# Softmax weights and values split into two parts and multiplied in three passes, with some of the softmax weights rounded by a second exponential

### What is the reference?

```python
def attention(latents, context, Wq, Wk, Wv, Wo):           # B=2, q_len=256, D=512, CTX=512
    hidden = jnp.concatenate([context, latents], axis=1)   # 768 keys
    q = (latents @ Wq.T).reshape(b, q_len, 16, 96)
    k = (hidden @ Wk.T).reshape(b, s_len, 4, 96)
    v = (hidden @ Wv.T).reshape(b, s_len, 4, 96)
    ...
    scores = jnp.einsum('bkgqd,bksd->bkgqs', q, k) * scale
    attn = softmax(scores, axis=-1)
    out = jnp.einsum('bkgqs,bksd->bkgqd', attn, v)
    return out.reshape(b, q_len, 16 * 96) @ Wo.T

def ffn(x, ...):                                           # the weights come as NF4 codes and scales
    Wg, Wu, Wd = dequant_nf4(gate), dequant_nf4(up), dequant_nf4(down)
    return (silu(x @ Wg.T) * (x @ Wu.T)) @ Wd.T            # inner size 1792

x = x + tanh(g_xattn) * attention(layernorm(x), ctx, ...)
x = x + tanh(g_ffn) * ffn(layernorm(x), ...)
```

### What was edited?

The softmax weights and the values are now kept as a high and a low F32R part, and their product is three matmuls per tile of 128 keys in place of one F32 matmul. In two chunks of three ScalarE takes the exponential twice from PSUM, once into a F32 tile and once into the F32R tile (the high part); in the third GpSimd copies the F32 tile into the F32R tile. VectorE subtracts for the low part. The ring of softmax weights has 3 places instead of 4, and the ring of query weights 3 instead of 4. Values leave the projections by a ScalarE copy and a VectorE subtraction instead of one VectorE copy. 64 bend steps lie in the attention positions instead of 80, and 36 behind them instead of 20. The last three dequantized tiles are written straight to the place from which they are split, with no way through HBM. Several buffers move or share memory.

```diff
@@ -21,14 +21,14 @@
...
 NCH = BLOCKS * KC
-RING, LAG = 4, 2
+RING, LAG = 3, 2
 FW = 3 * D
...
 QU = KV * OC
-WQ_RING = 4
+WQ_RING = 3
 
@@ -74,7 +74,7 @@
...
 UNIT_AT = {unit[:2]: u for u, unit in enumerate(UNITS + LEAD_UNITS)}
-HAS_HI = ("k", "kx", "q", "x")
+HAS_HI = ("k", "kx", "v", "vx", "q", "x")
 HI_TO = [sum(unit[0] in HAS_HI for unit in (UNITS + LEAD_UNITS)[:u]) for u in range(NU + 1)]
@@ -98,10 +98,12 @@
...
 
+TWICE = [k % KC < 2 for k in range(NCH)]
+
 COPY_AT, INVERT_AT, NORM_AT = LATE = tuple(KC - 1 + LAG + i for i in (0, 1, 3))
...
 
-WQ_HI, WQ_LO = [[max(Q_AT[q] - lead, 0) if q in Q_AT else None for q in range(NQ)] for lead in (4, 3)]
+WQ_HI, WQ_LO = [[max(Q_AT[q] - lead, 0) if q in Q_AT else None for q in range(NQ)] for lead in (3, 2)]
 
@@ -117,7 +119,9 @@
...
 UNIT_STEPS = {u: 1 for u in range(NU - 13, NU - 1)}
-ATT_STEPS = [2, 1, 2] * 16 + [1] * AHEAD + [2] * 7
+ATT_STEPS = [1, 1, 2] * 16 + [1] * 4 + [2] * 8 + [4] + [3] * 4
+
+DIRECT = MT - 3
 
@@ -138,9 +142,12 @@
...
 
-WF_LOAD = [max(DONE_AT[m] + 4, NCH // B + LAG + 1 if m < 2 else NCH - 1 if m < 4 else NCH if m < AHEAD else
-               NCH + LAST_OF[m - AHEAD] + 2) for m in range(MT)]
-WF_SPLIT = [at + 2 if m >= AHEAD else NCH + m - 2 if m >= 2 else NCH - 8 + 3 * m for m, at in enumerate(WF_LOAD)]
+
+WF_LOAD = [max(DONE_AT[m] + 4, NCH // B + LAG + 1 if m < 3 else NCH if m < AHEAD else NCH + LAST_OF[m - AHEAD] + 2)
+           for m in range(DIRECT)]
+WF_SPLIT = [at + (1 if at >= NCH + 2 * AHEAD else 2) if m >= AHEAD else NCH + m - 2 if m >= 3 else NCH - 8 + 3 * m
+            for m, at in enumerate(WF_LOAD)]
+WF_SPLIT += [max(DONE_AT[m] + 1, WF_SPLIT[-1] + 1 + m - DIRECT) for m in range(DIRECT, MT)]
 
...
@@ -190,6 +197,11 @@
...
 
+        sg = sb(raw, "sg", [P, 2, ROWS], F32)
+        hid = sb(raw, "hid", [P, ROWS], F32)
+        hT = [sb(raw, f"hT_{s}", [P, 2, ROWS], F32R) for s in ("hi", "lo")]
+        raw.close()
+
 
@@ -197,7 +209,7 @@
...
             kT[b] = [sb(att_kv, f"kT_{s}_{b}", [HD + 1, KV, KEYS], F32R) for s in ("hi", "lo")]
-            v[b] = sb(att_kv, f"v_{b}", [P, KT, KV, HD + 1], F32)
+            v[b] = [sb(att_kv, f"v_{s}_{b}", [P, KT, KV, n], F32R) for s, n in (("hi", HD + 1), ("lo", HD))]
 
@@ -207,19 +219,22 @@
...
 
-        prob = sb(att, "prob", [P, RING, 2, 512], F32)
+
+        raw = ExitStack()
+        prob_raw = sb(raw, "prob_raw", [P, RING, 2, 2, 512], F32)
+        raw.close()
+        prob = sb(att, "prob", [P, RING, 2, 2, 512], F32R)
         oS = sb(att, "oS", [HD + 1, 2, 512], F32)
         rB = sb(att, "rB", [HD, 2, 512], F32)
-        oP = sb(att, "oP", [P, OC, SEQ], F32)
+        raw = ExitStack()
+        oT_raw = sb(raw, "oT_raw", [P, 2, 2, OC, SEQ], F32)
+        raw.close()
         oT = sb(att, "oT", [P, 2, 2, OC, SEQ], F32R)
...
         wo_places = [(wo_late, wo_late_raw) if n == GROUPS - 2 else (wo, wo_raw) for n in range(GROUPS)]
-        sg = sb(att, "sg", [P, 2, ROWS], F32)
-        hid = sb(att, "hid", [P, ROWS], F32)
-        hT = [sb(att, f"hT_{s}", [P, 2, ROWS], F32R) for s in ("hi", "lo")]
         att.close()
...
@@ -278,13 +294,15 @@
...
         def places(kind, i, o):
+            if kind in ("v", "vx"):
+                return [(o[:, 0:KV * HD].rearrange("p (h d) -> p h d", h=KV), value_places(kind, i))]
             if kind in ("x", "x2"):
...
 
-        def value_place(kind, t):
+        def value_places(kind, t):
             b, tile = divmod(t, CT) if kind == "v" else divmod(t, XT)
-            return v[b][:, tile if kind == "v" else CT + tile, :, 0:HD]
+            return [part[:, tile if kind == "v" else CT + tile, :, 0:HD] for part in v[b]]
 
...
@@ -346,7 +368,9 @@
...
         def load_scales(on, i):
-            if i >= 2:
+            if i >= DIRECT + 2:
+                on.wait_ge(w_ready, i - 1)
+            elif i >= 2:
                 on.wait_ge(w_stored[i % 2], 16 * (i // 2))
@@ -357,10 +381,10 @@
...
         def load_wf(on, m):
-            if m < 2:
+            if m < 3:
                 on.wait_ge(pv_done, NCH // B)
             elif m < AHEAD:
-                on.wait_ge(pv_done if m >= 4 else st_done, NCH)
+                on.wait_ge(pv_done if m >= 5 else st_done, NCH)
             else:
...
@@ -564,11 +589,13 @@
...
                         bank_free(6, NU)
-                pe.wait_ge(exp_done, k + 1)
+                pe.wait_ge(p_lo, k + 1)
                 for a in range(2):
                     t = 2 * c + a
-                    mm = pe.matmul(bank[0:HD + 1, 6, :], v[b][:, t, g, :], prob[:, k % RING, a, :], start=t == 0,
-                                   stop=t == KT - 1)
+                    hi, lo = [prob[:, k % RING, part, a, :] for part in range(2)]
+                    pe.matmul(bank[0:HD + 1, 6, :], v[b][0][:, t, g, :], hi, start=t == 0, stop=False)
+                    pe.matmul(bank[0:HD, 6, :], v[b][1][:, t, g, :], hi, start=False, stop=False)
+                    mm = pe.matmul(bank[0:HD + 1, 6, :], v[b][0][:, t, g, :], lo, start=False, stop=t == KT - 1)
                 mm.then_inc(pv_done, 1)
@@ -667,7 +694,10 @@
...
             def round_wf(m):
-                act.wait_ge(wf_in[m], 16)
+                if m < DIRECT:
+                    act.wait_ge(wf_in[m], 16)
+                else:
+                    act.wait_ge(w_ready, m + 1)
                 act.copy(wf[:, m % AHEAD, 0, :], wf_raw[:, m % AHEAD, 1, :]).then_inc(wf_hi, 1)
@@ -693,8 +723,10 @@
...
                     ins.then_inc(unit_hi, 1)
-                if kind == "v" and i >= CT:
+                if kind == "v" and CT <= i < CT + OC:
                     round_wq(i - CT)
+                if u == NU - 3:
+                    round_wq(OC)
                 bend_steps(("unit", u))
@@ -704,8 +736,11 @@
...
                         act.wait_ge(pv_done, k - RING + 1)
-                    act.activation(prob[:, k % RING], bank[:, bass.ts(k % 2, 2), :], ACT.Exp, scale=SCALE
-                                   ).then_inc(exp_done, 1)
+                    scored = bank[:, bass.ts(k % 2, 2), :]
+                    ins = act.activation(prob_raw[:, k % RING, 1], scored, ACT.Exp, scale=SCALE)
+                    if TWICE[k]:
+                        ins = act.activation(prob[:, k % RING, 0], scored, ACT.Exp, scale=SCALE)
+                    ins.then_inc(exp_done, 1)
                 else:
@@ -752,13 +787,11 @@
...
                 for r in range(RT)[sl]:
-                    dve.tensor_scalar(xhat[:, r, :], xres[:, r, :], meanvar[:, r, 0:1], rstd[:, r:r + 1],
+                    dve.tensor_scalar(xhat[:, r % BR, :], xres[:, r, :], meanvar[:, r, 0:1], rstd[:, r:r + 1],
                                       ALU.subtract, ALU.mult).then_inc(xhat_done, 1)
...
 
-                if kind in ("v", "vx"):
-                    return dve.tensor_copy(value_place(kind, i), o[:, 0:KV * HD].rearrange("p (h d) -> p h d", h=KV))
                 for src, dst in places(kind, i, o):
@@ -812,6 +845,14 @@
...
 
+            def rest_of_prob(k):
+                if TWICE[k]:
+                    dve.wait_ge(exp_done, k + 1)
+                else:
+                    dve.wait_ge(p_hi, k + 1 - sum(TWICE[:k]))
+                dve.tensor_tensor(prob[:, k % RING, 1], prob_raw[:, k % RING, 1], f32(prob[:, k % RING, 0]),
+                                  ALU.subtract).then_inc(p_lo, 1)
+
             def invert_sums(n):
...
@@ -854,6 +896,8 @@
...
                 items(k, 0)
+                if 0 <= k - 1 < NCH:
+                    rest_of_prob(k - 1)
                 n = at_block(k, COPY_AT)
...
@@ -894,7 +938,7 @@
...
             for b in range(B):
-                pool.memset(v[b][:, :, :, HD:HD + 1], 1.0).then_inc(ones_done, 1)
+                pool.memset(f32(v[b][0][:, :, :, HD:HD + 1]), 1.0).then_inc(ones_done, 1)
             pool.wait_ge(zero_done, 2)
@@ -913,35 +957,42 @@
...
                         pool.wait_ge(bent, k + 1)
-                        pool.tensor_tensor(scale_in[:, i % 2, :], code_in[:, i % HELD, :].bitcast(F32),
-                                           scale_in[:, i % 2, :], ALU.mult).then_inc(w_ready, 1)
+                        to = scale_in[:, i % 2, :]
+                        if i >= DIRECT:
+                            pool.wait_ge(y_done, LAST_OF[i - AHEAD] + 1)
+                            to = wf_raw[:, i % AHEAD, 1, :]
+                        pool.tensor_tensor(to, code_in[:, i % HELD, :].bitcast(F32), scale_in[:, i % 2, :], ALU.mult
+                                           ).then_inc(w_ready, 1)
 
...
                 o, r = (t[0:HD, n % 2, :].rearrange("p (h s) -> p h s", h=2) for t in (oS, rB))
+                to = oT_raw[:, group % 2, 1]
                 if n % 2 == 0:
-                    if group:
-                        pool.wait_ge(o_lo, group)
-                    pool.tensor_tensor(oP[0:HD, 0:2, :], o, r, ALU.mult).then_inc(o_normed, 1)
+                    if group >= 2:
```

(43 more changed lines are left out.)

### What did one profiled run look like?

How to read it: one execution, slowest core, us unless ns; L and a number is a source line. 1 busy time by engine, 2 the same in 40 slices (tenths; PEclk the granted TensorE clock), 3 DMA queues, 4 the chain that set the end, 5 groups by cost and what they waited for, 6 DMA issues and landing times.

```text
span 450.3 us, 5361 instructions
## 1 busy us (share of the span) xinstructions
PE 421.6 (94%) x2008; PEld 331.4 (74%) x2008; DVE 240.1 (53%) x393; ACT 284.7 (63%) x279; POOL 173.9 (39%) x118
## 2 busy tenths in 40 slices
PE   5999888989999999999898998899599899999997
PEld 5999687666777776777676775566488798888875
DVE  3987556536463473544577644721469534533334
ACT  4365969299975678858857848987553479422010
POOL 5022033054961853929637606929044030400000
PEclk9999999989999999999999999999899999999999
DMA  8960102765635757368735448454474247340002
GB/s 278 335 182 6 43 25 70 227 194 111 212 105 165 182 182 181 83 192 251 231 96 204 88 140 226 160 157 167 142 219 148 63 167 256 140 135 6 0 1 93
DMA packets 24906, 65.99 MB, mean 147 GB/s; under 512 B 9392, under 2 KB 9648, under 8 KB 24880
## 3 DMA queue, kind: packets, MB, share of 16 engines
q1 hardware_dynamic: 24880, 65.65, 47.6%
HBM read 53.48 MB, written 12.09 MB: 146 GB/s over the span
## 4 chain that ended last, share of the span: by engine, by line
PE 73%; DVE 10%; DMA 8%; ACT 5%; issue 2%; SPq 1%; DVEq 0%
PE bank L458 15%; PE bank L460 14%; PE bank L459 14%; PE bank L570 14%; PE bank L536 4%; PE bank L556 4%; PE bank L552 4%; DMA den<-oS 4%; PE bank L553 4%; ACT code_in L683 3%; DVE negmax L804 2%; DMA qT_hi<-negmax 2%; DMA wq_raw<-in_wq_t 1%; DVE hT_lo L885 1%; DVE wf L773 1%
## 5 line engine op out<-in xcount | busy, mean ns | idle before, releaser
L683 ACT ACTIVATE code_in<-code_in 128x1536 f32<-128x1536 f32 (+1 forms) x112 | 165.8, 1484 | 1.3
L916 POOL TENSOR_TENSOR scale_in<-code_in,scale_in 128x1536 f32<-128x1536 f32 x14 | 50.1, 3576 | 105.0 <-ACT code_in L683 105.0
L570 PE MATMUL bank<-prob,v 128*97 128x512 f32 x192 | 90.2, 593 | 0.0
L804 DVE TENSOR_REDUCE negmax<-bank 128x1 fp32r<-128x768 f32 x64 | 61.1, 955 | 40.3 <-PE bank L536 40.1
L707 ACT ACTIVATE prob<-bank 128x1024 f32<-128x1024 f32 x48 | 48.8, 1016 | 41.9 <-PE bank L556 41.7
L458 PE MATMUL bank<-xT_hi,wf 128*128 128x256 f32 (+1 forms) x160 | 52.6, 329 | 1.5 <-DVE wf L773 0.9
L536 PEld LDWEIGHTS bank<-kT_hi,qT_hi 96*128 96x128 f32 x128 | 36.8, 313 | 23.0 <-DVE negmax L804 13.4
L536 PE MATMUL bank<-kT_hi,qT_hi 96*128 96x512 f32 (+1 forms) x128 | 45.8, 439 | 7.6 <-DVE negmax L804 6.6
L460 PE MATMUL bank<-xT_hi,wf 128*128 128x256 f32 (+1 forms) x160 | 52.2, 326 | 0.0
L459 PE MATMUL bank<-xT_lo,wf 128*128 128x256 f32 (+1 forms) x160 | 52.0, 325 | 0.0
L570 PEld LDWEIGHTS bank<-prob,v 128*97 128x97 f32 x192 | 29.9, 164 | 28.0 <-issue 26.6
(11 more groups left out here) (102 smaller groups left out, 855.1 us busy)
## 6 DMA issues: line engine op xcount, KB each, us to landing
code_in<-in_codes SPq DMA_DIRECT2D x14, 768.0 KB, 6.6
scale_in<-in_absmax SPq DMA_DIRECT2D x28, 384.0 KB, 5.8
ffn_weights<-scale_in SPq DMA_DIRECT2D x14, 768.0 KB, 4.5
wf_raw<-ffn_weights SPq DMA_DIRECT2D x14, 768.0 KB, 4.9
wq_raw<-in_wq_t SPq DMA_DIRECT2D x24, 256.0 KB, 6.0
wo_raw<-in_wo_t SPq DMA_DIRECT2D x7, 768.0 KB, 7.4
rB<-softmax_sums SPq DMA_DIRECT2D x16, 192.0 KB, 3.4
ctx_raw<-in_ctx_t SPq DMA_DIRECT2D x8, 256.0 KB, 7.0
```

The lines of the kernel that those rows point to most:

```text
L570: mm = pe.matmul(bank[0:HD + 1, 6, :], v[b][:, t, g, :], prob[:, k % RING, a, :], start=t == 0, stop=t == KT - 1)
L683: act.activation(src.bitcast(F32), src if j == 0 else src.bitcast(F32), ACT.Prelu, bias=bias, scale=scale, alpha=alpha).then_inc(bent, 1)
L804: dve.tensor_reduce(negmax[:, n % 2, t:t + 1], bank[:, 4:6, :].rearrange("p a n -> p (a n)")[:, 0:KEYS], AX.X, ALU.max, negate=True).then_ ...
L916: pool.tensor_tensor(scale_in[:, i % 2, :], code_in[:, i % HELD, :].bitcast(F32), scale_in[:, i % 2, :], ALU.mult).then_inc(w_ready, 1)
```

### How long did it take before?

| what | value |
|---|---|
| median of 3 runs | 452.05 us (450.91 to 452.56) |
| the profiled execution | 452.04 us, span 450.3 us |
| PE busy | 421.6 us (94%) |
| PEld busy | 331.4 us (74%) |
| ACT busy | 284.7 us (63%) |
| DVE busy | 240.1 us (53%) |
| POOL busy | 173.9 us (39%) |
| DMA | 65.99 MB, 147 GB/s |
| chain of waits | PE 73%, DVE 10%, DMA 8%, ACT 5%, issue 2% |

### What happened to the run time?

Run time went up by 13.1%.

The changed kernel takes 512.19 us (median of 4 runs, 510.1 to 514.09), against 452.31 us for the kernel before (median of 4). The ratio is 1.131 (95% interval 1.125 to 1.137): 60 us slower, where 8 us faster was forecast.

The account below looks back on a forecast made before the run. TensorE was taken to bound attention, busy 222 of 230 us. A 15 us gain in its matmuls less 7 us of costs made 8 us faster: 444 us, range 435 to 454.

Parts of the forecast that it names:

- 7 us of cost: Whole kernel: 5 us for late maxima and exponentials, 1 for values leaving projections in two steps, 1 for moved steps and tiles.
- TensorE saves about 15 us: Values product in attention: six three-pass matmuls replace four records, 0.31 us less per chunk over 48 chunks, about 15 us.
- VectorE gets 61 us of subtractions: VectorE in attention: 48 added subtractions of 1,024 columns, about 1.3 us each, 61 us in all.
- 85% busy is still under TensorE, so 5 us for late maxima and exponentials: Attention: VectorE 181 and ScalarE 185 us busy of 215, with less slack; sometimes late maxima and exponentials cost 5 us.
- The way to the other side: Attention: subtractions before 30 maxima cost TensorE 0.6 us each, 18 us; about 456 us. Chance of slower 0.14.
- The clock: TensorE's granted clock in attention, 80 to 310 us: read as near full speed throughout, no loss priced.
- The moved steps and the three tiles that skip HBM cost 1 us: Behind attention: 24 us of bend steps find ScalarE mostly idle, tiles skipping HBM cost nothing; 1 us for both.
- The second exponential: ScalarE in attention: 32 more exponentials of 1,016 ns, 33 us more busy time, against 24 us of bend steps lost.

### Why was the prediction wrong?

The forecast was 444 us, 8 us faster; the kernel takes 512.2 us. Its sum set 7 us of cost against 15 us of gain. Between the two profiled executions the cost is 73 us (45 us more idle time of TensorE and 28 us more lost to half clock) against a gain of 11.

**The main cause.** The change puts 48 subtractions with both inputs in SBUF into VectorE's program, and GpSimd works on SBUF for much of attention. Such a subtraction takes 1.2 us alone, but when GpSimd is in the middle of an instruction with two inputs it stands still until that ends: 27 of 28 ended 1.08 or 1.09 us behind GpSimd. They take up to 4.5 us each and 102 us in all in place of 59. The subtraction stands in front of the row maxima, and TensorE waits for those (38 us in place of 7) and three times for the low parts themselves (11.5 us in attention, 7.3 the longest); and TensorE's clock falls to half in and behind the long waits (31 us lost in place of 3). With four kinds of GpSimd's two-input work cut to a few columns the kernel took 461.2 us, so 51 of the 60 us were gone. With one input of the subtraction moved to PSUM and GpSimd's work left whole, all 48 took 1.21 to 1.23 us, whatever they overlapped with. This is the rule of the Trainium skill, "SBUF — State Buffer", section "Who interferes with whom": "A DVE instruction with two SBUF inputs contends with a GpSimd instruction that reads SBUF", where DVE is VectorE. The traces agree: beside such a GpSimd instruction a subtraction cut to 16 columns took 3.27 us, and one of 1,024 columns with one input in PSUM 1.23 us.

The two parts of the subtraction's cost make each other worse. Against the kernel with both GpSimd's and VectorE's work cut (443.9 us), the plain lengths with few waits for GpSimd add 17 us (461.2, with GpSimd's work cut alone), the waits with almost no length add 28 (472.0, with the subtraction alone cut to 16 columns), and both together 68 (512.2).

**TensorE saves about 15 us.** The prediction took 0.31 us off each of 48 chunks. The mechanism was right and the size somewhat high. Six three-pass matmuls follow one another every 0.23 us at full clock, 1.40 us a chunk in place of 1.72, and TensorE's work at full clock fell by 11 us, from 418.2 to 407.1. With the work of both GpSimd and VectorE cut to a few columns the saving reaches the end: 443.9 us, 2.1% or 9.5 us below the kernel before.

**VectorE gets 61 us of subtractions.** This is the step that failed: 48 subtractions were priced at 1.3 us, 61 us in all, and they took 2.13 us in the mean, 102 us in all. The 1.3 us came from a mean, 1,922 ns for 1,536 columns. The trace of before has that same group as 1,745 ns at least, 1,751 in the median and 4,167 at most: 13 instances alike and one of more than twice the length, the only one that began while GpSimd was in the middle of a two-input instruction. The waiting could be read before the change; the prediction priced 48 more such subtractions by the mean.

```profile
L773 DVE TENSOR_TENSOR wf<-wf_raw,wf x14: 1745/1751/4167, 280.5 to 433.9; 128x1536 fp32r<-128x1536 f32 x14
```

**85% busy is still under TensorE, so 5 us for late maxima and exponentials.** It failed with the step above. Even undisturbed subtractions aren't free here: with GpSimd's work cut, and 61.5 us of subtractions left, the kernel took 461.2 us, and with the subtractions cut as well 443.9, 17 us less. So the plain length of the subtractions costs about 17 us, not 5, and would have used up the gain by itself. Of the 12 us of idle time in it, 6 are waits for the maxima, 3 for the DMA that carries them and 2 for the low parts.

**The way to the other side.** The prediction named the subtraction in front of the maxima, rightly, but priced it at 0.6 us at each of 30 maxima, and gave 456 us; its own terms give 457, or 462 with the 5 us for lateness kept. Twelve of the blocks show waits of 0.9 to 4.1 us at one place, before the second maximum, and the clock was left out.

**The clock.** The prediction read it near full speed and put its loss at nothing; 28 us of the added time are lost to it. Eight matmuls added in each of the 15 places where TensorE waits for a block's second maximum, 28 us of work, made the kernel 6.5 us faster: 18 us of them fell into idle time, and the loss to the half clock fell from 31 to 15 us. The Trainium skill, "TensorE: Matmul & The Clock Gate", section "Terms", puts the penalty at the throttled time times one less the granted share; that would be an estimate of 39 us for the 78.5 us here. The trace gives 31, since TensorE was busy for 62.8 of them.

**The moved steps and the three tiles that skip HBM cost 1 us.** That held: the time from the last values matmul to the end is 139.7 us in place of 140.7. The second exponential costs little too: TensorE waits for an exponential in attention once for 3.9 us, where it waited once for 1.8 us before, and with the work of both GpSimd and VectorE cut its idle time between 80 and 375 us is 15.1 us, against 14.8 before.

What stays open: how the 51 us divide between the stretched subtractions and GpSimd being early. The kernel with one input in PSUM recovers 25 us while it pays for a new wait of 33 us, which fits the first, but a kernel without that new wait was not tried. Nor was one with both inputs in SBUF and the subtraction behind the maxima in VectorE's program, or with GpSimd's long instructions at other times, so how much of the loss order alone would give back is not shown.

### What carries over to other kernels?

Before you give VectorE an instruction with two inputs in SBUF, look at what GpSimd does at that time, and price it at its own length plus the rest of a GpSimd instruction; an input in PSUM kept it free here, but holds the bank longer. Read min, median and max of a group rather than its mean: one instance of 4.2 us among 1.75 us ones is a contention that you are about to multiply. When an instruction is put in front of one that TensorE waits for, count the clock as well as the wait, since here each microsecond of added idle time came with 0.6 us lost to half clock (28 us to 45).

### What did the runs show of the hardware?

- A VectorE subtraction of 16 columns took up to 3.45 us, against 0.16 us undisturbed: the wait for GpSimd didn't depend on how much VectorE had to do. In 26 of 26 cases it ended 0.03 or 0.04 us behind GpSimd's two-input instruction, and the subtraction of 1,024 columns ended 1.08 or 1.09 us behind in 27 of 28.
- It goes the other way as well: GpSimd's subtraction for the query weights, 1,286 ns in the mean before, took 1,577 ns in the changed kernel, 1,293 in the median and 2,446 at most. The six that began during one of VectorE's subtractions took 2.24 to 2.26 us and ended 1.12 or 1.13 us behind it.
- A GpSimd cast, with one input, held VectorE's subtraction up as well: with most of GpSimd's two-input work cut, the longest subtraction, 1.84 us, began 0.76 us before a cast ended.
- Adding matmuls whose results are thrown away made a kernel faster (505.7 against 512.2 us).
